# A DLRM tower on one core: another order behind the last gather, evictions shared with VectorE, and indices loaded between two tables

## The chip, the core and the metric

The kernel runs on one core of one Trainium2 chip (trn2). The time is the device time of one execution in microseconds (us); lower is better. The engines are TensorE (PE, with its weight loads, PEld), VectorE (DVE), ScalarE (ACT), GpSimd (POOL) and SyncE (SP, which here only issues DMAs).

## The reference

For each of 2048 samples there are one dense vector `x` of 128 numbers and 26 embedding rows of 128 numbers, one from each of 26 tables. The 27 vectors are multiplied pairwise, and the 351 products with `x` go through a small MLP:

```python
e = stack([tbl_f[ids[:, f]] for f in range(26)], axis=1)      # 2048 x 26 x 128
combined = concatenate([x[:, None, :], e], axis=1)            # 27 vectors a sample
inter = einsum('bfd,bgd->bfg', combined, combined)[:, IU0, IU1]   # 351 pairs i < j
h = concatenate([x, inter, x], axis=1)                        # 607 columns
h = maximum(h @ W_top1 + b_top1, 0)                           # 607 -> 512
h = maximum(h @ W_top2 + b_top2, 0)                           # 512 -> 256
y = h @ W_top3                                                # 256 -> 1
```

## The kernel before, in words

The batch is cut into 16 tiles of 128 samples; two tiles make a chunk. The order of work is one list of events, written by `schedule()` (L118); each engine walks through the same list and does its own part of each event, with semaphores between the engines. PE therefore works strictly in the order of the list.

**Embedding rows.** Eighteen tables are gathered: GpSimd issues one indirect DMA of 128 rows for each table and tile (L374), 18 in a tile and 288 in all. A tile's 18 gathers make five units (4, 4, 4, 3, 3 tables). PE transposes a unit into one PSUM bank (`unit`, L387), and ScalarE copies it into `emb` (`take_unit`, L484). After unit 4 of a tile ScalarE also places `x` (L489). The other eight, small tables lie in SBUF, split into a high and a low half, and a row is picked by matmuls with a one-hot matrix (`pick`, L418; four matmuls each, 34 picks for a chunk). VectorE builds the one-hot matrices four picks ahead from the indices in `ids_sb` (`build_one_hot`, L572); ScalarE casts a table to its high half (L542), and VectorE subtracts to get the low half (`split_table`, L578). At the start VectorE first builds four one-hot matrices and then splits the first two tables.

**Pairs.** PE multiplies groups of four samples with themselves (`gram_batch`, L402; 8 batches of 4 matmuls a tile), and ScalarE evicts each batch to `gram` (L503). The products are in the wrong layout for the MLP, so they take a trip through memory: eight DMAs write them to a scratch (four large "own" parts, L258, and four small "wrapped" parts, L259), and three DMAs read them back as `raw_pairs` (L294). The wrapped parts are needed only by the parts 1 and 2 of the three. VectorE splits each part in high and low (`split_pairs`, L595 and L597).

**MLP.** A plain fp32 matmul has two entries in the trace, one on the split pairs has one. So layer one has four sums of 11 entries (2 on `x`, 9 on pairs), layer two has two sums (16 entries for both), and layer three has one sum of 4. The sums alternate between the two banks of `mlp_ps`, and ScalarE evicts each of them (L529, L533, L536). A span q is a chunk for q up to 6, and one tile for q = 7 (tile 14) and q = 8 (tile 15).

**The fillers.** `filler(t)` (L105) lists what PE does between the units of tile t: at even t two picks, then the Gram batches of tile t-1, then the other picks; at odd t a pick, the Gram batches of t-1, the MLP of span (t-3)/2 and picks. At t = 15 there are no picks left. Behind the last unit (tile 15, unit 4) come the Gram batches of tile 15, the event `write`, and then the whole MLP of span 7 and of span 8, one after the other.

**Queues.** At an even t the SP queue runs `load_x`, two loads of picked indices (`load_ids`, L273), the eight scratch writes and three reads of a chunk (`bounce`, L301 on), a store of results, and then at the odd t the next `load_x` and two `load_ids`. The last tile's eight writes are shared: SP issues those of two members, ScalarE's queue those of the other two, and ScalarE waits in its own order until they are issued. SP then waits for all eight, and issues the three reads.

## Time and profile before

| | us |
|---|---|
| median of three runs | 407.78 |
| lowest and highest of them | 406.82, 408.72 |
| the profiled execution | 406.76 |
| its span in the trace | 404.9 |
| PE busy | 370.7 (92%) |
| PEld busy | 351.2 (87%) |
| POOL busy | 277.3 (68%) |
| DVE busy | 198.2 (49%) |
| ACT busy | 167.2 (41%) |

The span runs from the first to the last instruction of the trace; the execution's own time is 1.9 us longer. Durations below come from this one execution. The mean granted clock of PE was 0.979 of full speed. Its two levels are 2.4 GHz (1.00) and 1.2 GHz (0.50).

### The profile page before, as it was taken

The page shows a single profiled execution, that of the slowest core. Times are in us where ns is not written, and L with a number is a line of the kernel's source. Part 1 is how long each engine was busy: PE and PEld are TensorE (multiplying, and loading weights), DVE is VectorE, ACT ScalarE, POOL GpSimd, SP SyncE. Part 2 cuts the span into 40 slices and gives each one's busy share as a digit, 9 for nine tenths or more (in the row PEclk, how much of TensorE's full clock was granted, in tenths as well). Part 3 has the DMA queues.
Part 4 walks back from the last instruction along what each step waited for, and adds up shares of the span by engine and source line. Part 5 has one row for each costly group of instructions (what it writes and reads, how often), then busy time and mean ns, then how long its engine had stood idle before and what let it go on. Part 6 is the DMA issues. An engine that isn't in the chain of part 4 may idle for free.

```text
span 404.9 us, 7375 instructions
## 1 busy us (share of the span) xinstructions
PE 370.7 (92%) x2976; PEld 351.2 (87%) x2976; DVE 198.2 (49%) x338; ACT 167.2 (41%) x360; POOL 277.3 (68%) x292
## 2 busy tenths in 40 slices
PE   0777999799999999999999999999999999898787
PEld 0677998799999989999999989999999989896776
DVE  1899693431668063922576163913385164601010
ACT  3261626163443436253435335353535335353322
POOL 5777777777777777777777777777777777772000
PEclk9998999699999999999999999999999999999969
DMA  8688526762285225652265428632475323633210
GB/s 207 263 292 221 87 79 102 171 116 80 64 154 152 97 53 117 166 135 58 72 167 134 96 56 131 167 112 55 78 174 127 89 62 90 159 75 75 35 29 2
DMA packets 62571, 46.55 MB, mean 115 GB/s; under 512 B 41845, under 2 KB 56405, under 8 KB 62538
## 3 DMA queue, kind: packets, MB, share of 16 engines
q1 hardware_dynamic: 51194, 26.88, 29.9%
q0 software_dynamic: 9216, 18.89, 17.2%
q10 hardware_dynamic: 2128, 0.31, 0.5%
q8 instruction: 24, 0.39, 0.4%
q14 instruction: 9, 0.07, 0.1%
HBM read 38.69 MB, written 7.36 MB: 114 GB/s over the span
## 4 chain that ended last, share of the span: by engine, by line
PE 60%; POOL 21%; issue 8%; DMA 7%; ACT 2%; ACTq 1%
POOL rows L374 21%; PE mlp_ps L458 20%; PE turn_ps L418 19%; PE gram_ps L402 16%; DMA rows<-tbl,index 6%; PE unit_ps L387 5%; ACT emb L484 1%; ACTq L258 1%; ACTq L259 0%; ACT emb L517 0%; DMA index<-gathered_ids 0%; ACT hidden L529 0%; ACT hidden L533 0%; ACT emb L489 0%; ACT gram L503 0%
## 5 line engine op out<-in xcount | busy, mean ns | idle before, releaser
L374 POOL DMA_INDIRECT rows<-tbl,index x288 | 277.1, 962 | 89.8 <-issue 85.4
L572 DVE TENSOR_TENSOR one_hot<-ids_sb,row_ps 128x512 fp32r<-128x512 int32 x272 | 166.8, 679 | 150.0 <-PE turn_ps L418 144.4
L418 PE MATMUL turn_ps<-one_hot,halves 128*128 128x256 f32 x1088 | 157.0, 297 | 6.9 <-DVE one_hot L572 5.4
L418 PEld LDWEIGHTS turn_ps<-one_hot,halves 128*128 128x128 f32 x1088 | 142.7, 196 | 10.4 <-DVE one_hot L572 6.0
L402 PE MATMUL gram_ps<-emb 128*108 128x108 f32 x1024 | 106.6, 262 | 5.3 <-ACT emb L489 4.4
L402 PEld LDWEIGHTS gram_ps<-emb 128*108 128x108 f32 x1024 | 102.5, 174 | 7.9 <-ACT emb L484 6.9
L503 ACT COPY gram<-gram_ps 108x432 f32<-108x432 f32 x128 | 66.5, 519 | 46.2 <-PE gram_ps L402 41.2
L484 ACT COPY emb<-unit_ps 128x512 f32<-128x512 f32 (+1 forms) x80 | 43.7, 547 | 77.9 <-PE unit_ps L387 74.8
L387 PE MATMUL unit_ps<-eye_sb,rows 128*128 128x128 f32 x288 | 46.7, 281 | 14.2 <-DMA rows<-tbl,index 14.0
L387 PEld LDWEIGHTS unit_ps<-eye_sb,rows 128*128 128x128 f32 x288 | 34.1, 144 | 19.4 <-issue 13.5
L458 PE MATMUL mlp_ps<-pairs,wp 117*128 117x256 f32 (+1 forms) x324 | 50.4, 301 | 0.0
L458 PEld LDWEIGHTS mlp_ps<-pairs,wp 117*128 117x128 f32 x324 | 43.5, 196 | 1.2
L458 PE MATMUL mlp_ps<-hidden,w_sb 128*128 128x256 f32 (+3 forms) x180 | 40.6, 369 | 3.0 <-ACT hidden L529 1.5
L517 ACT COPY emb<-turn_ps 128x256 f32<-128x256 f32 x64 | 20.8, 379 | 39.6 <-PE turn_ps L418 39.6
L458 PEld LDWEIGHTS mlp_ps<-hidden,w_sb 128*128 128x128 f32 (+1 forms) x180 | 27.7, 180 | 9.2 <-ACT hidden L533 2.3
L529 ACT ACTIVATE hidden<-mlp_ps,b_sb 128x256 f32<-128x256 f32 (+1 forms) x36 | 16.1, 451 | 36.3 <-PE mlp_ps L458 30.4
L595 DVE CAST pairs<-raw_pairs 117x256 fp32r<-117x256 f32 (+1 forms) x27 | 8.4, 312 | 39.7 <-DMA raw_pairs<-last_scratch 32.7
L458 PE MATMUL mlp_ps<-x_mlp,wx_sb 128*128 128x256 f32 (+1 forms) x72 | 20.7, 369 | 3.1 <-ACT hidden L529 3.1
L533 ACT ACTIVATE hidden<-mlp_ps,b_sb 128x256 f32<-128x256 f32 (+1 forms) x18 | 8.2, 453 | 15.6 <-PE mlp_ps L458 15.6
L458 PEld LDWEIGHTS mlp_ps<-x_mlp,wx_sb 128*128 128x128 f32 x72 | 11.3, 195 | 3.5 <-ACT hidden L529 3.3
L597 DVE TENSOR_TENSOR pairs<-raw_pairs,pairs 117x256 fp32r<-117x256 f32 (+1 forms) x27 | 10.7, 397 | 0.9
L536 ACT COPY hidden<-mlp_ps 1x256 f32<-1x256 f32 (+1 forms) x9 | 3.0, 339 | 15.8 <-PE mlp_ps L458 15.8
(14 smaller groups left out, 28.9 us busy)
## 6 DMA issues: line engine op xcount, KB each, us to landing
ids_sb<-picked_ids SPq DMA_DIRECT2D x32, 256.0 KB, 6.7
gram_scratch<-gram SPq DMA_DIRECT2D x28, 182.2 KB
rows<-tbl,index POOLq DMA_INDIRECT x288
gram<-tbl SPq DMA_DIRECT2D x6, 512.0 KB, 6.9
raw_pairs<-gram_scratch SPq DMA_DIRECT2D x21, 117.0 KB
emb<-tbl SPq DMA_DIRECT2D x2, 640.0 KB, 14.5
gram_scratch<-gram SPq DMA_DIRECT2D x28, 42.2 KB
x_tile<-x_t SPq DMA_DIRECT2D x16, 64.0 KB
```

What stands on the lines that cost most here:

```text
L374: nc.gpsimd.indirect_dma_start(out=rows[:, n % ROW_SLOTS, a, :], out_offset=None, in_=tables[f], in_offset=bass.IndirectOffsetOnAxis(ap=in ...
L387: last = nc.tensor.transpose(unit_ps[:, a * TILE:(a + 1) * TILE], rows[:, n % ROW_SLOTS, a, :], eye_sb[:, :])
L402: last = nc.tensor.matmul(gram_ps[n % 2][0:GROUP_COLS, a * GROUP_COLS:(a + 1) * GROUP_COLS], group, group, start=True, stop=True)
L418: last = nc.tensor.matmul(turn_ps[(NT * c + turn) % 2][:, a * CHUNK:(a + 1) * CHUNK], halves[:, half, at:at + DIM], one_hot[:, (PICKS * c ...
L458: last = nc.tensor.matmul(o, lhs, rhs, start=(k == 0 and i == 0), stop=(k == LAST_K[acc] and i == len(pieces) - 1))
L484: nc.scalar.copy(emb_place(t, PLACE[UNITS[u][0]], size), unit_ps[:, 0:size * TILE].rearrange("d (f q s) -> d f q s", f=size, s=MEMBERS)).t ...
L503: nc.scalar.copy(to[0:GROUP_COLS, :, :, q0:q0 + BATCH_GROUPS], gram_ps[n % 2][0:GROUP_COLS, 0:BATCH_GROUPS * GROUP_COLS].rearrange("r (q g ...
L517: last = nc.scalar.copy(emb_place(CHUNK_TILES * c + j, place, size), src[:, :, j])
L529: nc.scalar.activation(h1[:, acc, 0:n], src[:, 0:n], ACT.Relu, bias=b1_sb[:, acc:acc + 1]).then_inc(mlp_taken, 1)
L572: nc.vector.tensor_tensor(one_hot[:, i % RING, 0:size], ids_sb[:, slot, 0:size], row_ps[:, at:at + 1].broadcast_to([P, size]), ALU.is_equa ...
L595: nc.vector.tensor_copy(high, whole).then_inc(pairs_high, 1)
L597: nc.vector.tensor_tensor(pairs[:, 1, k, col:col + n], whole, high.bitcast(F32), ALU.subtract).then_inc(pairs_split, 1)
```

## The change

It has four parts.

1. At the start the SP queue loads a turn's indices behind the first of its two tables and not behind both. VectorE splits the first two tables before it builds its first one-hot matrices.
2. At even tiles four picks stand ahead of the Gram batches, where two stood.
3. Behind the last gather: layer three of span 6 moves from before the last unit to behind the Gram batches of tile 15. VectorE evicts it, and all sums of span 7. The `x` part of span 8's layer one moves ahead of span 7's layer two. The rest of span 8's layer one goes by parts (part 0 for all four sums, then part 1, then part 2), into four open sums in four PSUM banks that are free by then. Of span 8's sums ScalarE evicts layer one's 0 and 2, layer two's first and the results; VectorE evicts the other three.
4. The last tile's own parts are written before its wrapped parts. Part 0 is read when the own parts have landed. SP reads parts 0 and 2, and ScalarE's queue reads part 1.

`y_row` moves for the last three spans to a free place in `emb`, so that a store holds up no eviction.

```diff
 def filler(t):
-        return picks[:2] + gram + picks[2:]
+        return picks[:4] + gram + picks[4:]
...
+    if t == TILES - 1:
+        return split + gram + one + two
     return picks[:1] + split + gram + one + picks[1:3] + two + picks[3:] + three
...
     out += [("gram", TILES - 1, b) for b in range(GRAM_BATCHES)] + [("write",)]
-    for q in range(LAST_Q, LAST_Q + 2):
-        out += [("pairs", q, k) for k in range(PAIR_TILES)] + sum(layers(q), [])
-    return out
+    one, two, three = layers(LAST_Q)
+    out += layers(LAST_Q - 1)[2] + [("pairs", LAST_Q, k) for k in range(PAIR_TILES)] + one
+    out += [("dense",)] + two + three
+    for k in range(PAIR_TILES):
+        out += [("pairs", LAST_Q + 1, k), ("sums", k)]
+    return out + sum(layers(LAST_Q + 1)[1:], [])
...
+        last_sums = [bank[:, 0:TILE] for bank in [unit_ps, row_bank] + turn_ps]
...
+        def write_last(engine, members):
+            engine.wait_ge(gram_taken, GRAM_BATCHES * TILES)
+            for s in members:
+                write_own(engine, last_gram[1], last_scratch[1], s, own_out)
+            for s in members:
+                write_wrapped(engine, last_gram[1], last_scratch[1], s, wrapped_out)
+
+        def read_last(engine, k):
+            engine.wait_ge(own_out, 16 * MEMBERS)
+            if k > 0:
+                engine.wait_ge(wrapped_out, 16 * MEMBERS)
+            engine.wait_ge(pairs_in[k], 16 * CHUNKS)
+            read_part(engine, last_scratch[1], GROUPS, TILE, k)
...
             for turn in range(NT):
-                for n in turn_tables(turn):
+                first, *more = turn_tables(turn)
+                load_table(first)
+                load_ids(0, turn)
+                for n in more:
                     load_table(n)
-                load_ids(0, turn)
...
-            bounce_tile(1)
-            store(LAST_Q)
-            store(LAST_Q + 1)
+            write_last(sp, range(2))
+            read_last(sp, 0)
+            read_last(sp, 2)
+            for q in range(LAST_Q - 1, LAST_Q + 2):
+                store(q)
...
+                elif k == 0 and q == LAST_Q and acc >= 1:
+                    pe.wait_ge(mid_taken, 1 + before)
...
+            def last_dense():
+                for acc in range(H1_TILES):
+                    (lhs, rhs), = products(LAST_Q + 1, acc, 0)
+                    nc.tensor.matmul(last_sums[acc], lhs, rhs, start=True, stop=False)
+
+            def last_part(k):
+                pe.wait_ge(pairs_split, PAIR_TILES * (LAST_Q + 1) + k + 1)
+                for acc in range(H1_TILES):
+                    pieces = products(LAST_Q + 1, acc, k + 1)
+                    for i, (lhs, rhs) in enumerate(pieces):
+                        last = nc.tensor.matmul(last_sums[acc], lhs, rhs, start=False,
+                                                stop=(k == PAIR_TILES - 1 and i == len(pieces) - 1))
+                    if k == PAIR_TILES - 1:
+                        last.then_inc(sums_ready, 1)
...
         def _(act):
...
                 elif kind == "write":
-                    act.wait_ge(gram_taken, GRAM_BATCHES * TILES)
-                    write_members(act, last_gram[1], last_scratch[1], range(2, MEMBERS), last_out)
+                    write_last(act, range(2, MEMBERS))
+                elif kind == "dense":
+                    read_last(act, 1)
+                elif kind == "sums" and which[0] == PAIR_TILES - 1:
+                    take_last(0)
+                    take_last(2)
...
         def _(dve):
...
+            def take_mid(acc):
+                dve.wait_ge(mlp_ready, ACCS * LAST_Q + acc + 1)
+                src = mlp_ps[(ACCS * LAST_Q + acc) % 2][:, 0:TILE]
+                if acc < H1_TILES:
+                    relu(h1[:, acc, 0:TILE], src, b1_sb[:, acc:acc + 1]).then_inc(mid_taken, 1)
...
+            def take_results(q):
+                dve.wait_ge(mlp_ready, ACCS * (q + 1))
+                src = mlp_ps[(ACCS * (q + 1) - 1) % 2][0:1, 0:SPANS[q][1]]
+                nc.vector.tensor_copy(y_row(q), src).then_inc(mid_taken, 1)
...
-            for i in range(RING):
-                build_one_hot(i)
             for event in events:
...
+                elif event == ("unit", 0, 0):
+                    for i in range(RING):
+                        build_one_hot(i)
```

The lists of instructions below give each engine's program, not times; in them an fp32 matmul counts once. First PE around the last unit of rows (`unit_ps<-eye_sb,rows x3`), before:

```order
L387 MATMUL unit_ps<-eye_sb,rows 128x128 x3
L458 MATMUL mlp_ps<-hidden,w_sb 128x256 x4
L458 MATMUL mlp_ps<-hidden,w_sb 1x256 x2
L387 MATMUL unit_ps<-eye_sb,rows 128x128 x3
L402 MATMUL gram_ps<-emb 108x108 x32
L458 MATMUL mlp_ps<-x_mlp,wx_sb 128x128
L458 MATMUL mlp_ps<-pairs,wp 128x128 x9
```

and now:

```order
L430 MATMUL unit_ps<-eye_sb,rows 128x128 x3
L512 MATMUL mlp_ps<-hidden,w_sb 128x256 x5
L430 MATMUL unit_ps<-eye_sb,rows 128x128 x3
L445 MATMUL gram_ps<-emb 108x108 x32
L512 MATMUL mlp_ps<-hidden,w_sb 1x256 x2
L512 MATMUL mlp_ps<-x_mlp,wx_sb 128x128
L512 MATMUL mlp_ps<-pairs,wp 128x128 x9
```

Layer three of span 6 (`1x256`) stood ahead of the last unit and the 32 Gram matmuls, and now stands behind them.

PE behind the second sum of span 7's layer two, that is from its layer two on, before:

```order
L458 MATMUL mlp_ps<-hidden,w_sb 128x128 x8
L458 MATMUL mlp_ps<-hidden,w_sb 1x128 x2
L458 MATMUL mlp_ps<-x_mlp,wx_sb 128x128
L458 MATMUL mlp_ps<-pairs,wp 128x128 x9
L458 MATMUL mlp_ps<-x_mlp,wx_sb 128x128
L458 MATMUL mlp_ps<-pairs,wp 128x128 x9
```

and now, from the last pairs of span 7's layer one:

```order
L512 MATMUL mlp_ps<-pairs,wp 128x128 x9
L524 MATMUL unit_ps<-x_mlp,wx_sb 128x128
L524 MATMUL row_bank<-x_mlp,wx_sb 128x128
L524 MATMUL turn_ps<-x_mlp,wx_sb 128x128 x2
L512 MATMUL mlp_ps<-hidden,w_sb 128x128 x8
L512 MATMUL mlp_ps<-hidden,w_sb 1x128 x2
L531 MATMUL unit_ps<-pairs,wp 128x128 x3
L531 MATMUL row_bank<-pairs,wp 128x128 x3
L531 MATMUL turn_ps<-pairs,wp 128x128 x6
L531 MATMUL unit_ps<-pairs,wp 128x128 x3
L531 MATMUL row_bank<-pairs,wp 128x128 x3
L531 MATMUL turn_ps<-pairs,wp 128x128 x6
L531 MATMUL unit_ps<-pairs,wp 128x128 x3
```

The four `x_mlp` matmuls now stand ahead of span 7's layer two, and the pairs of span 8 come in rounds over four banks.

VectorE in the same place, before:

```order
L595 CAST pairs<-raw_pairs 117x256
L597 TENSOR_TENSOR pairs<-raw_pairs,pairs 117x256
L595 CAST pairs<-raw_pairs 117x128
L597 TENSOR_TENSOR pairs<-raw_pairs,pairs 117x128
L595 CAST pairs<-raw_pairs 117x128
L597 TENSOR_TENSOR pairs<-raw_pairs,pairs 117x128
```

and now:

```order
L692 CAST pairs<-raw_pairs 117x256
L694 TENSOR_TENSOR pairs<-raw_pairs,pairs 117x256
L715 COPY emb<-mlp_ps 1x256
L692 CAST pairs<-raw_pairs 117x128
L694 TENSOR_TENSOR pairs<-raw_pairs,pairs 117x128
L692 CAST pairs<-raw_pairs 117x128
L694 TENSOR_TENSOR pairs<-raw_pairs,pairs 117x128
```

The copy of span 6's results (`emb<-mlp_ps 1x256`) now stands ahead of the splits of span 7's pairs.

PE at tile 4, one of the even tiles, before:

```order
L387 MATMUL unit_ps<-eye_sb,rows 128x128 x3
L418 MATMUL turn_ps<-one_hot,halves 128x256 x8
L402 MATMUL gram_ps<-emb 108x108 x16
L387 MATMUL unit_ps<-eye_sb,rows 128x128 x4
L402 MATMUL gram_ps<-emb 108x108 x16
L418 MATMUL turn_ps<-one_hot,halves 128x256 x4
L387 MATMUL unit_ps<-eye_sb,rows 128x128 x4
L418 MATMUL turn_ps<-one_hot,halves 128x256 x32
```

and now:

```order
L430 MATMUL unit_ps<-eye_sb,rows 128x128 x3
L461 MATMUL turn_ps<-one_hot,halves 128x256 x16
L445 MATMUL gram_ps<-emb 108x108 x12
L430 MATMUL unit_ps<-eye_sb,rows 128x128 x4
L445 MATMUL gram_ps<-emb 108x108 x16
L430 MATMUL unit_ps<-eye_sb,rows 128x128 x4
L445 MATMUL gram_ps<-emb 108x108 x4
L461 MATMUL turn_ps<-one_hot,halves 128x256 x28
```

The last Gram batch now stands behind two more picks (eight matmuls) and one more unit.

## Rows read from the trace of the kernel before

**Rows 1.** The page, sections 4 and 5: chain by engine, and the gathers' group.
```profile
PE 60%; POOL 21%; issue 8%; DMA 7%; ACT 2%; ACTq 1%
...
L374 POOL DMA_INDIRECT rows<-tbl,index x288 | 277.1, 962 | 89.8 <-issue 85.4
```

**Rows 2.** Timeline: start us, length us, engine line operation, [idle before <-releaser].
```profile
73.08 1.12 PE L387 MATMUL unit_ps<-eye_sb,rows 128*128 128x128 f32 x4 [3.19 <-DMA rows<-tbl,index]
...
272.11 0.42 PEld L387 LDWEIGHTS unit_ps<-eye_sb,rows 128*128 128x128 f32 x4 [0.77 <-DMA rows<-tbl,index]
```

**Rows 3.** Timeline of GpSimd, three of its 288 gathers.
```profile
30.21 2.01 POOL L374 DMA_INDIRECT rows<-tbl,index  x1 [0.31 <-issue]
...
263.14 0.97 POOL L374 DMA_INDIRECT rows<-tbl,index  x1 [0.30 <-issue]
...
366.39 0.94 POOL L374 DMA_INDIRECT rows<-tbl,index  x1 [0.31 <-issue]
```

**Rows 4.** Timeline of the SP queue in tile 11: indices for the picked tables.
```profile
262.56 1.03 SPq L273 DMA_DIRECT2D ids_sb<-picked_ids  x2
```

**Rows 5.** Timeline of the start: ScalarE and VectorE.
```profile
13.46 1.04 ACT L542 CAST halves<-gram 128x1024 fp32r<-128x1024 f32 x1 [0.35 <-DMA gram<-tbl]
...
15.80 2.35 DVE L578 TENSOR_TENSOR halves<-gram,halves 128x1024 fp32r<-128x1024 f32 x2
...
18.07 4.86 DVE L572 TENSOR_TENSOR one_hot<-ids_sb,row_ps 128x512 fp32r<-128x512 int32 x8
...
29.91 2.88 DVE L578 TENSOR_TENSOR halves<-emb,halves 128x1280 fp32r<-128x1280 f32 x2
```

**Rows 6.** Timeline around the last unit of rows.
```profile
370.27 0.23 DVE L595 CAST pairs<-raw_pairs 117x128 fp32r<-117x128 f32 x1 [15.01 <-DMA raw_pairs<-last_scratch]
...
370.53 0.29 DVE L597 TENSOR_TENSOR pairs<-raw_pairs,pairs 117x128 fp32r<-117x128 f32 x1
...
370.84 1.02 PE L458 MATMUL mlp_ps<-hidden,w_sb 128*1 128x256 f32 x4 [0.56 <-ACT hidden L533]
...
371.80 0.55 PE L387 MATMUL unit_ps<-eye_sb,rows 128*128 128x128 f32 x3
```

**Rows 7.** The chain of waits from the last Gram batches: start us, length us, what.
```profile
373.16 6.60 PE gram_ps L402 x64
...
385.31 4.08 PE mlp_ps L458 x22
...
389.83 3.63 PE mlp_ps L458 x16
...
393.90 5.67 PE mlp_ps L458 x48
...
400.02 2.07 PE mlp_ps L458 x16
...
402.53 0.61 PE mlp_ps L458 x4
```

**Rows 8.** Timeline: weight loads of the last tile's first layer.
```profile
394.43 0.30 PEld L458 LDWEIGHTS mlp_ps<-x_mlp,wx_sb 128*128 128x128 f32 x2 [0.22 <-issue]
...
394.65 1.08 PEld L458 LDWEIGHTS mlp_ps<-pairs,wp 117*128 117x128 f32 x9
...
395.65 0.30 PEld L458 LDWEIGHTS mlp_ps<-x_mlp,wx_sb 128*128 128x128 f32 x2
```

**Rows 9.** Timeline: the last tile's trip through memory.
```profile
380.33 1.63 ACTq L258 DMA_DIRECT2D last_scratch<-gram  x1
...
386.79 2.46 SPq L294 DMA_DIRECT2D raw_pairs<-last_scratch  x3
...
389.33 0.23 DVE L595 CAST pairs<-raw_pairs 117x128 fp32r<-117x128 f32 x1 [16.77 <-DMA raw_pairs<-last_scratch]
```

**Rows 10.** Windows A:B: us, busy of each engine (count), granted clock, DMA share, GB/s.
```profile
72.00:74.00 2.00, 0.92 (x5) 0.92 (x6) 0.00 (x0) 0.00 (x0) 1.39 (x3) 0.57 0.73 171
...
387.00:388.00 1.00, 1.00 (x7) 1.00 (x7) 0.00 (x0) 0.37 (x1) 0.00 (x0) 0.50 0.00 0
```

152 lines of the change are left out of this document (109 added, 43 removed).

## Prediction

> **What bounds the kernel now.** I read the page first, then the chain of waits, then who waits for gathers, then the tail instruction by instruction. The chain is PE for 60% of the span and GpSimd for 21% [rows 1]. The GpSimd share lies at the start: it ends with the gathers of tile 2's third unit, for which PE sat idle 3.19 us until 73.08 [rows 2]. From there to the end the chain runs on PE.
>
> PE is not far ahead of the gathers, though. GpSimd takes 962 ns for one, and 85.4 us in all lie between them as issue [rows 1]; (277.1 + 85.4) / 288 makes 1.26 us each, which no edit here changes. In tile 11 the last gather of the second unit ends at 263.14 + 0.97 = 264.11 [rows 3], and PE's weight load still waits for it until 272.11 [rows 2]: 8.0 us to land, beside two loads of indices issued at 262.56 [rows 4]. The last gather of all ends at 366.39 + 0.94 = 367.33 [rows 3], and PE takes it at 371.80 [rows 6], without a wait, 4.5 us later. So the middle of the kernel is held from two sides, and only the tail is PE's own.
>
> The tail is serial. Call the end of the last Gram matmul G; before it is 373.16 + 6.60 = 379.76 [rows 7]. The last layer three ends at 402.53 + 0.61 = 403.14, which is G + 23.38 [rows 7]. Only a small copy and a store follow, and they stay.
>
> **Ahead of G.** Layer three of span 6 leaves the path there. Its four entries wait 0.56 us for ScalarE's eviction, and 371.80 - 370.84 = 0.96 us later the last unit follows [rows 6]: 1.52 us. What is late next is that unit's gather; it must land 3.0 us behind its end (370.28 against 367.33) instead of 4.5. The indices' loads that made it 8.0 in tile 11 don't exist in tile 15, so I take it as landed. G comes 1.52 us sooner.
>
> **Behind G, before.** From G to the layer three of span 7 at 393.90 are 14.14 us. At the full clock this work is short: a sum of layer one is 394.65 - 394.43 = 0.22 us for `x` and 395.65 - 394.65 = 1.00 us for nine pairs [rows 8], four are 4.88; layer two is 2.07; each layer adds 0.45 us until its last sum is evicted (399.57 to 400.02, 402.09 to 402.53) [rows 7]. That is 4.88 + 0.14 of pipeline + 2.07 + 0.90 = 7.99. The other 6.15 us are two things. ScalarE issues its four writes from 380.33 on [rows 9], and the evictions stand behind them in its order: PE restarts only at 385.31 [rows 7]. And after that idle time the granted clock is 0.50, the lower of the two levels [rows 10]: 22 entries take 4.08 us against 2.58, and layer two 3.63 against 2.07 [rows 7], 3.06 us in all. About 3.1 are left for the wait.
>
> **Behind G, now.** All times are from G.
> - Layer three of span 6 comes first: 1.02 us [rows 6].
> - VectorE copies its results, and the three splits of span 7's pairs stand behind this copy in its order. Before, they were over by then. For a VectorE copy of 256 from PSUM there is no row. From below the 128-column cast is 0.23 us [rows 6]; from above a one-hot of 512 columns, which also reads PSUM, is 4.86 / 8 = 0.61 [rows 5]. I take 0.45 with the handshake: 1.47. A split is 370.53 + 0.29 - 370.27 = 0.55 us [rows 6], three end at 3.12. PE does the first sum's pairs as they come, its last three 0.33 us later: 3.45. Without this new wait it would be 2.2, so it costs 1.2 us, in pieces of under 0.8.
> - Three more sums, 3.66 (7.11), the four `x` parts of span 8, 0.88 (7.99), and layer two, 2.07 (10.06). VectorE's evictions hide behind them. A VectorE eviction of 128 columns is again without a row; it is no less than 0.15 (0.61 less three quarters) and I take it no more than 0.45. With the handshake I use 0.40, near ScalarE's 0.45: 10.46. Layer three 0.61 (11.07), the copy 0.40, the first split of span 8, 0.55: 12.02.
> - 36 pair entries at 0.111 make 4.00, with 0.15 of pipeline 16.17. The splits of parts 1 and 2 hide behind part 0, which is 1.33.
> - Eviction 0.40, layer two 2.07, eviction 0.40, layer three 0.61: 19.65.
>
> So the tail is 23.38 - 19.65 = 3.73 us shorter. The last tile's data must be there at 11.47. Before, the first read starts 386.79 - 380.33 = 6.46 us after the first write, and the first split 2.54 us after that [rows 9]. Even if nothing of part 4 of the change worked, that is at about 0.57 + 6.46 + 2.54 = 9.6. So the own parts first, the early read and the second queue earn nothing here; they only widen a cover of 1.9 us.
>
> The Trainium skill says ("DMA: Bandwidth & Descriptors", Issuing engines are not separate DMA queues) that a second issuing engine saves only the time to issue. By it, too, the read on ScalarE's queue would be worth one issue of three at most, and in my sum it is worth nothing.
>
> **The start.** VectorE is busy without a gap from the splits at 15.80 to those that end at 29.91 + 2.88 [rows 5]. It could be earlier there: the indices land one table sooner and six one-hots in a row follow the first splits. But the fourth table now stands behind a second 256 KB load, and ScalarE's cast of it at 13.46 already waits for it [rows 5]. With a delay between nothing and 1.5 us, the splits end at 16.7 to 18.2 instead of 18.15: a gain of 0 to 1.5, and I take 0.9. All of it runs into the wait at 73.08 [rows 2], unless the DMAs that delay this gather also come sooner, since the SP queue is released by PE's progress.
>
> **Even tiles.** Two more picks and one more unit ahead of the last Gram batch make the scratch writes later by about 1.4 us (eight pick entries 0.96, a unit 0.44). PE does the same work, so the order itself costs nothing. But the SP queue goes straight from writes and reads to the next indices [rows 4], and the gathers at odd tiles land beside these. There PE waited already, 0.77 us in tile 11 [rows 2]. 0.9 sooner and 1.4 later nearly cancel. I put start and middle together at 0, with ends of -1.5 and +1.5 us.
>
> **Sum.** -1.52 - 3.73 = -5.25 us, against 406.76 of the profiled execution: 401.5. This execution was a fast one; the middle of it and the three runs is 407.3, and from there the forecast is 402.0. The median of the three alone (407.78) would give 402.5.
>
> **Rivals.**
> - A, more: the start's 0.9 us carries through, and VectorE's evictions are near 0.15 us, three times 0.2 less. 402.0 - 0.9 - 0.6 = 400.5. For it: PE has 4.5 us to the last gather. Against: the 8.0 us landing in tile 11. Chance 0.20.
> - B, the clock: the tail stays at the lower level for as long as before, because PE idles several times. 3.06 us come back: 405.1. For it: every stretch at 0.50 here follows an idle time [rows 10]. Against: those were 3.1 and 3.19 us, mine are under 0.8 each, and span 8 has waits of 0.45 without a fall. Chance 0.08.
> - C, half given back: gathers land later at odd tiles, and PE waits 0.5 to 1 us in a few, or GpSimd itself is later. 402.0 + 2 = 404.0. Of the latter: one gather took 2.01 us instead of 0.94 while VectorE split a table from 29.91 on [rows 3, 5]. If each of the four pairs of splits hit so, GpSimd's end moves by up to 2 us. Chance 0.14.
> - D, slower: the later index loads make the gathers of two odd tiles as late as at 73.08. Each is a wait of some 2.7 us more and then the lower clock, at 3.06 us: two are 11.5, giving 413.5; the gain is gone from the first (407.8). [...] Against: the largest wait after 73.08 is 0.77. Chance 0.05, and 0.02 for one stall alone.
>
> On C the Trainium skill ("SBUF — State Buffer", SBUF: two separate sides) says that a VectorE operation with two SBUF inputs and GpSimd exclude each other on a shared port. By that rule the eight splits, now earlier, meet other gathers; that is the 2.01 us row, and the rule changes which gathers are long, not how many.
>
> **How the numbers follow.** The forecast (401 to 403.3) has 0.51. The range of 8 in 10 goes from 399.8, a little below A, to 405.3, past B and C; D and a part of A stay out. A measurement of this kernel tells 0.5% (2.0 us) from no change: faster means below 405.7. Forecast, A and C are faster, and B mostly (0.07): 0.92, of which I take off 0.04 for what I haven't thought of. Within 0.5%: 0.08. Slower: 0.04.
>
> **What would show it.** In the profile after, the last Gram matmul should end near 378.2; PE should stand no longer than 0.8 us at a time behind it, at a clock of 1.00 throughout. ScalarE should show no eviction between G and the last tile's. The first cast of span 8's pairs should follow a PE result, not a DMA. Waits for gathers after the first 80 us should stay below 2 us in total. Wrong would be: a window at 0.50 behind G, a wait of VectorE for `last_scratch` in span 8, or a G later than 379.8.

## The result and the profile after

| | before | now |
|---|---|---|
| median of 20 runs, us | 407.95 | 406.07 |
| lowest and highest, us | 406.46, 414.52 | 400.51, 412.17 |
| profiled execution, us | 406.76 | 408.35 |
| its span, us | 404.9 | 405.1 |
| its mean granted clock | 0.979 | 0.979 |

The change makes the kernel faster: the ratio is 0.9906, with a 95% interval of 0.9878 to 0.9934. That is 404.1 us where before has 407.95, inside the range (399.8 to 405.3) and 2 us above the forecast of 402.0. The ratios here compare runs within 1.5% of each kernel's fastest, which leaves out 9 of the 20 runs of the changed kernel (all with a mean clock of 0.979 or less) and 2 of the 20 of before. Plain medians stand beside the ratios: here they give 406.07 / 407.95 = 0.995, and 406.07 lies above the range.

The profiled execution of the new kernel is not one of its quick ones, and so shows well where a part of the gain went. (Of its 408.35 us 3.2 lie outside the span of the trace, where before it was 1.9; this difference has no explanation here.) From its page, the chain by engine and the gathers' group, which answer to [rows 1]:

```profile
PE 51%; POOL 28%; issue 9%; DMA 9%; ACT 2%; DVE 1%
...
L417 POOL DMA_INDIRECT rows<-tbl,index x288 | 279.2, 969 | 89.9 <-issue 85.3
```

The 288 gathers take 279.2 us instead of 277.1, and GpSimd's share of the chain is 28% instead of 21%. In the timeline (start, length, engine, line, operation, and in brackets the idle time before it) PE's weight loads wait for gathers at four places, 7.0 us in all. Before had four too, but 4.9 us in all: 3.39 at 73.08 (3.19 for PE itself), 0.23 at 226.81, 0.77 at 272.11 and 0.55 at 317.19 [rows 2 has the two largest]. Two of the four places now:

```profile
74.04 0.42 PEld L430 LDWEIGHTS unit_ps<-eye_sb,rows 128*128 128x128 f32 x4 [2.08 <-DMA rows<-tbl,index]
...
319.75 0.42 PEld L430 LDWEIGHTS unit_ps<-eye_sb,rows 128*128 128x128 f32 x4 [1.77 <-DMA rows<-tbl,index]
...
368.61 0.94 POOL L417 DMA_INDIRECT rows<-tbl,index  x1 [0.30 <-issue]
```

(The other two waits are 1.37 us at 115.60 and 1.80 at 229.07.) The last gather starts at 368.61, 2.2 us later than the 366.39 of [rows 3]. The chain from the last Gram batches on, against [rows 7]:

```profile
373.87 6.59 PE gram_ps L445 x64
...
382.38 7.19 PE mlp_ps L512 x42
...
400.13 2.04 PE mlp_ps L512 x16
...
402.69 0.61 PE mlp_ps L512 x4
```

G, the end of the last Gram matmul, is 373.87 + 6.59 = 380.46, and the last layer three ends at 403.30, G + 22.84. Why this is not G + 19.65 is told by the windows (us, busy time and count of PE, PEld, DVE, ACT, POOL, then the granted clock):

```profile
380.00:385.00 5.00, 4.46 (x32) 3.34 (x31) 2.05 (x8) 0.77 (x2) 0.00 (x0) 1.00 0.39 57
385.00:386.00 1.00, 1.00 (x8) 1.00 (x7) 0.35 (x1) 0.00 (x0) 0.00 (x0) 0.59 0.95 112
386.00:391.00 5.00, 5.00 (x25) 5.00 (x25) 0.70 (x2) 0.00 (x0) 0.00 (x0) 0.50 0.23 48
391.00:392.00 1.00, 1.00 (x6) 1.00 (x6) 0.00 (x0) 0.00 (x0) 0.00 (x0) 0.50 0.00 0
392.00:393.00 1.00, 1.00 (x11) 1.00 (x10) 0.33 (x1) 0.00 (x0) 0.00 (x0) 1.00 0.00 0
```

The clock is at its lower level, 1.2 GHz, for 6.8 us, from 385.2 on, in which PE is busy throughout. Ahead of it, from G on, PE had been idle for 0.55 us at most; the timeline there, and the second such place, at 395.40:

```profile
381.45 0.41 DVE L715 COPY emb<-mlp_ps 1x256 f32<-1x256 f32 x1 [20.80 <-PE mlp_ps L512]
...
382.38 1.48 PE L512 MATMUL mlp_ps<-pairs,wp 117*128 117x128 f32 x9 [0.55 <-DVE pairs L694]
...
383.90 0.35 DVE L698 TENSOR_SCALAR hidden<-mlp_ps,b_sb 128x128 f32<-128x128 f32 x1 [0.65 <-PE mlp_ps L512]
...
395.40 0.55 PE L531 MATMUL unit_ps<-pairs,wp 117*128 117x128 f32 x3 [0.83 <-DVE pairs L694]
```

The two ends are told apart by four numbers. The last gather is 2.2 us later; G follows it 11.85 us behind instead of 13.37, so 1.5 us sooner; the tail is 3.8 us shorter as long as the clock holds (19.58 us, see the first experiment, against 23.38); and the clock gives back 22.84 - 19.58 = 3.26. From 403.14: + 2.2 - 1.5 - 3.8 + 3.26 = 403.3, the end that is seen. This is bookkeeping: it says where the two traces differ, and only the experiments can say why.

### The profile page after: what moved, and what is told of

It reads as the page before. It is cut to its first block, busy times and chain, and to the rows that moved or that the text cites. A ratio compares the mean times of both kernels' runs of the same rounds, so it can differ in the third digit from the quotient of the medians.

```text
span 405.1 us, 7376 instructions
## 1 busy us (share of the span) xinstructions
PE 369.9 (91%) x2976; PEld 351.3 (87%) x2976; DVE 201.4 (50%) x349; ACT 163.5 (40%) x349; POOL 279.4 (69%) x292
## 4 chain that ended last, share of the span: by engine, by line
PE 51%; POOL 28%; issue 9%; DMA 9%; ACT 2%; DVE 1%
POOL rows L417 28%; PE turn_ps L461 17%; PE mlp_ps L512 16%; PE gram_ps L445 13%; DMA rows<-tbl,index 8%; PE unit_ps L430 4%; ACT emb L594 1%; DMA index<-gathered_ids 0%; PE turn_ps L531 0%; ACT emb L561 0%; PE unit_ps L531 0%; PE row_bank L531 0%; ACT emb L566 0%; PE turn_ps L524 0%; DVE hidden L698 0%
## 5 line engine op out<-in xcount | busy, mean ns | idle before, releaser
L417 POOL DMA_INDIRECT rows<-tbl,index x288 | 279.2, 969 | 89.9 <-issue 85.3
L669 DVE TENSOR_TENSOR one_hot<-ids_sb,row_bank 128x512 fp32r<-128x512 int32 x272 | 166.2, 681 | 134.4 <-PE turn_ps L461 134.3
L461 PE MATMUL turn_ps<-one_hot,halves 128*128 128x256 f32 x1088 | 155.0, 297 | 7.7 <-DVE one_hot L669 7.6
L512 PE MATMUL mlp_ps<-pairs,wp 117*128 117x256 f32 (+1 forms) x288 | 46.5, 308 | 0.5 <-DVE pairs L694 0.5
L512 PEld LDWEIGHTS mlp_ps<-pairs,wp 117*128 117x128 f32 x288 | 40.0, 199 | 2.0 <-DVE pairs L694 0.7
L512 PE MATMUL mlp_ps<-hidden,w_sb 128*128 128x256 f32 (+3 forms) x180 | 39.3, 359 | 2.0 <-DVE hidden L698 1.0
L619 ACT ACTIVATE hidden<-mlp_ps,b_sb 128x256 f32<-128x256 f32 x28 | 13.3, 475 | 24.3 <-PE mlp_ps L512 24.3
L512 PE MATMUL mlp_ps<-x_mlp,wx_sb 128*128 128x256 f32 (+1 forms) x64 | 19.0, 378 | 0.0
L675 DVE TENSOR_TENSOR halves<-gram,halves 128x1024 fp32r<-128x1024 f32 x6 | 7.2, 1222 | 8.3 <-ACT halves L632 8.3
L512 PEld LDWEIGHTS mlp_ps<-x_mlp,wx_sb 128*128 128x128 f32 x64 | 10.1, 196 | 0.4 <-issue 0.4
## 6 DMA issues: line engine op xcount, KB each, us to landing
emb<-tbl SPq DMA_DIRECT2D x2, 640.0 KB, 14.1
```

What stands on the lines that cost most here:

```text
L417: nc.gpsimd.indirect_dma_start(out=rows[:, n % ROW_SLOTS, a, :], out_offset=None, in_=tables[f], in_offset=bass.IndirectOffsetOnAxis(ap=in ...
L461: last = nc.tensor.matmul(turn_ps[(NT * c + turn) % 2][:, a * CHUNK:(a + 1) * CHUNK], halves[:, half, at:at + DIM], one_hot[:, (PICKS * c ...
L512: last = nc.tensor.matmul(o, lhs, rhs, start=(k == 0 and i == 0), stop=(k == LAST_K[acc] and i == len(pieces) - 1))
L619: nc.scalar.activation(h1[:, acc, 0:n], src[:, 0:n], ACT.Relu, bias=b1_sb[:, acc:acc + 1]).then_inc(mlp_taken, 1)
L669: nc.vector.tensor_tensor(one_hot[:, i % RING, 0:size], ids_sb[:, slot, 0:size], row_ps[:, at:at + 1].broadcast_to([P, size]), ALU.is_equa ...
```

## The experiments

Line numbers of helpers differ a little between these kernels. "Last gather" is the start of GpSimd's last gather, and "end" the end of the last layer three; the last three columns are from one profiled execution each. "Low" marks those in which the clock fell to its lower level at some point between G and that end.

| what runs | ratio to before | 95% | median, us (runs) | last gather | G | end |
|---|---|---|---|---|---|---|
| before | 1 | - | 407.95 (20) | 366.39 | 379.76 | G + 23.38, low |
| the change | 0.9906 | 0.9878, 0.9934 | 406.07 (20) | 368.61 | 380.46 | G + 22.84, low |
| tail alone | 0.9891 | 0.9840, 0.9941 | 403.71 (6) | 365.00 | 377.20 | G + 19.58 |
| start as before | 0.9842 | 0.9802, 0.9882 | 404.50 (6) | 367.51 | 378.26 | G + 23.84, low |
| picks as before | 0.9941 | 0.9905, 0.9976 | 406.87 (12) | 366.08 | 378.41 | G + 22.83, low |
| new start alone | 1.0047 | 1.0017, 1.0076 | 410.61 (13) | 368.90 | 382.28 | G + 30.3, low |
| VectorE's new start order | 0.9893 | 0.9849, 0.9938 | 402.62 (6) | 366.23 | 378.32 | G + 19.6 |
| SP's new start order | 0.9879 | 0.9838, 0.9920 | 404.32 (6) | 367.06 | 378.78 | G + 23.84, low |
| reads as before | 0.9912 | 0.9877, 0.9947 | 405.81 (12) | 368.04 | 378.80 | G + 19.58 |
| span 7's splits early | 0.9794 | 0.9762, 0.9826 | 400.88 (6) | 366.05 | 377.65 | G + 18.51 |
| span 8's splits early | 0.9847 | 0.9808, 0.9886 | 402.03 (6) | 367.66 | 378.97 | G + 18.7 |
| both early | 0.9787 | 0.9756, 0.9818 | 400.19 (6) | 367.25 | 381.27 | G + 17.62 |
| all last writes on SP | 1.0060 | 1.0038, 1.0083 | 410.56 (6) | 366.37 | 380.33 | G + 26.4, low |
| one-input splits | 0.9762 | 0.9729, 0.9796 | 398.99 (6) | 364.50 | 378.57 | G + 17.76 |

The last gather doesn't fix G. With the new order ahead of G the distance between the two goes from 10.8 us (start as before, reads as before) to 14.1 (one-input splits). So a last gather that is 2 us later in one profile is not by itself 2 us of time.

**The tail alone.** The changed kernel, with the start and the picks of before.

```diff
-        return picks[:4] + gram + picks[4:]
+        return picks[:2] + gram + picks[2:]
...
-                first, *more = turn_tables(turn)
-                load_table(first)
-                load_ids(0, turn)
-                for n in more:
+                for n in turn_tables(turn):
                     load_table(n)
+                load_ids(0, turn)
...
+            for i in range(RING):
+                build_one_hot(i)
             for event in events:
...
-                elif event == ("unit", 0, 0):
-                    for i in range(RING):
-                        build_one_hot(i)
```

> The changed kernel with its start (part 1) and its even tiles (part 2) as before, so only parts 3 and 4. Theory 1 (the start costs: in the changed kernel GpSimd's last gather starts at 368.61 instead of 366.39, because four of VectorE's table splits now run singly and each meets a gather, and all of these 2.2 us reach the last Gram matmul): last gather near 366.4, end of the last Gram matmul near 378.2, ratio to the kernel before about 0.987, 1.5 to 2 us faster than the changed kernel. Theory 2 (the start is absorbed by the wait for gathers near 74 us, and the four picks ahead of the Gram batches cost instead): the same time here, so this run alone doesn't tell them apart, the next two do. Theory 3 (neither matters, the changed kernel loses its gain to the lower clock in the tail): no faster than the changed kernel, and windows at 0.50 behind the last Gram matmul.

It takes 0.9891. Its chain and windows, in an execution of 398.6 us in which the clock held:

```profile
370.61 6.59 PE gram_ps L443 x64
379.12 5.16 PE mlp_ps L510 x42
385.22 1.80 PE mlp_ps L510 x16
393.61 2.04 PE mlp_ps L510 x16
```
```profile
378.00:385.00 7.00, 6.46 (x53) 6.08 (x53) 3.10 (x11) 0.00 (x0) 0.00 (x0) 1.00 0.49 66
385.00:388.00 3.00, 2.56 (x22) 2.07 (x21) 0.70 (x2) 0.00 (x0) 0.00 (x0) 1.00 0.21 60
388.00:393.00 5.00, 4.17 (x37) 4.09 (x36) 1.92 (x8) 0.55 (x2) 0.00 (x0) 1.00 0.00 0
```

G is 377.20 and the last layer three ends at 396.78: 19.58 us, where the sum said 19.65. The same 42 entries take 5.16 us here and 7.19 in the changed kernel's profile; of the rows shown only the clock differs. What I had expected of the start's part did not come: the ratio is 0.15% under the change's, not 0.3 to 0.5%, and the last gather starts at 365.00 and not near 366.4.

**The start as before, four picks kept.** The edit is the one above without its first two lines.

```diff
-                first, *more = turn_tables(turn)
-                load_table(first)
-                load_ids(0, turn)
-                for n in more:
+                for n in turn_tables(turn):
                     load_table(n)
+                load_ids(0, turn)
...
+            for i in range(RING):
+                build_one_hot(i)
             for event in events:
...
-                elif event == ("unit", 0, 0):
-                    for i in range(RING):
-                        build_one_hot(i)
```

> The changed kernel with the start as before (one-hots first, indices behind both tables), four picks kept. Theory 1: last gather back at 366.4, time 2 us under the changed kernel (ratio about 0.986). Theory 2: no more than 0.5 us under it (ratio 0.990 or more), with waits for gathers at odd tiles as in the changed kernel (1.2 to 1.9 us each, four of them).

0.9842 against 0.9906 is 0.64% (2.6 us), but this pair alone says too much: the intervals just meet, and two other kernels with the old start, the tail alone (0.9891) and the reads as before (0.9912), lie close to the change. The mean of all 24 runs of these three is 404.6 us; that of all 32 runs of the change and of "picks as before", which have the new start, is 406.3. That is 1.7 us, or 0.4%, with a standard error of 0.8 us, and it takes the picks and the reads to be free. The last gather, too, missed its expectation: 367.51, not 366.4. In this kernel's profile the clock falls at another place. The timeline and the windows:

```profile
388.51 0.60 PE L510 MATMUL mlp_ps<-hidden,w_sb 128*1 128x128 f32 x4 [0.44 <-DVE hidden L696]
389.94 0.55 PE L529 MATMUL unit_ps<-pairs,wp 117*128 117x128 f32 x3 [0.83 <-DVE pairs L692]
```
```profile
388.00:390.00 2.00, 0.72 (x6) 0.31 (x5) 1.17 (x5) 0.00 (x0) 0.00 (x0) 1.00 0.01 2
...
391.00:392.00 1.00, 1.00 (x10) 1.00 (x9) 0.00 (x0) 0.00 (x0) 0.00 (x0) 0.78 0.00 0
392.00:402.00 10.00, 8.97 (x41) 8.10 (x40) 1.05 (x3) 1.10 (x3) 0.00 (x0) 0.51 0.00 0
```

PE works 0.72 of 2 us around layer three of span 7, in gaps of 0.44 and 0.83, and the whole last tile then runs at the lower level.

**Two picks, the new start kept.**

```diff
-        return picks[:4] + gram + picks[4:]
+        return picks[:2] + gram + picks[2:]
```

> The changed kernel with two picks ahead of the Gram batches again, the new start kept. Theory 1: the same time as the changed kernel within 0.7 us (ratio 0.989 to 0.992), last gather at 368.6, since GpSimd holds PE. Theory 2: 1 to 2 us faster than the changed kernel, and fewer waits of PE for gathers.

0.9941, so the four picks cost nothing; if anything they gain 0.35%, but the intervals overlap and the medians (406.87, 406.07) are as close. The last gather starts at 366.08 here, with the new start, where I had expected 368.6. The next experiment says why.

**The new start alone, in the kernel before.**

```diff
-                for n in turn_tables(turn):
+                first, *more = turn_tables(turn)
+                load_table(first)
+                load_ids(0, turn)
+                for n in more:
                     load_table(n)
-                load_ids(0, turn)
...
-            for i in range(RING):
-                build_one_hot(i)
             for event in events:
...
+                elif event == ("unit", 0, 0):
+                    for i in range(RING):
+                        build_one_hot(i)
```

> The kernel before with the new start alone (first indices between two tables, table splits ahead of the first one-hots). Theory 1: GpSimd's last gather 2.2 us later, near 368.6, and the time 1 to 2.2 us longer than before (ratio 1.003 to 1.005). My forecast on record (start between -1.5 and +1.5 us, taken as a gain of 0.9 that is absorbed): ratio 0.998 to 1.000. Theory 2: 1.000.

Slower by 0.47%, with the interval wholly above 1. This is the clearest sign that the start is a cost by itself. A part of it goes with the clock: at a mean clock of 0.975 five runs of this kernel average 409.7 us and five of before on the same chip 408.4, which leaves 1.3 us.

Two things change at the start. First, the splits come later and not sooner. The cast of the fourth table waits for a load that now stands behind the indices, and starts 3.9 us later than the 13.46 of [rows 5]; PE, which waits for VectorE's one-hots behind the splits, goes on 2.2 us later. First two rows of the changed kernel, then one of before:

```profile
17.39 1.04 ACT L632 CAST halves<-gram 128x1024 fp32r<-128x1024 f32 x1 [3.70 <-DMA gram<-tbl]
28.09 1.34 PE L461 MATMUL turn_ps<-one_hot,halves 128*128 128x256 f32 x8 [1.86 <-DVE one_hot L669]
```
```profile
25.86 1.33 PE L418 MATMUL turn_ps<-one_hot,halves 128*128 128x256 f32 x8 [2.13 <-DVE one_hot L572]
```

By 74 us PE waits for a gather in both kernels, and goes on at 74.05 and 73.08, so that a part of this delay is absorbed there.

Second, a split can hold up a gather, and most splits now come singly where before had them in pairs [rows 5]:

```profile
6.39 1.23 DVE L675 TENSOR_TENSOR halves<-gram,halves 128x1024 fp32r<-128x1024 f32 x1 [3.38 <-ACT halves L632]
6.79 1.64 POOL L417 DMA_INDIRECT rows<-tbl,index  x1 [0.30 <-issue]
...
15.01 1.22 DVE L675 TENSOR_TENSOR halves<-gram,halves 128x1024 fp32r<-128x1024 f32 x1
15.12 1.92 POOL L417 DMA_INDIRECT rows<-tbl,index  x1 [0.30 <-issue]
...
18.46 1.23 DVE L675 TENSOR_TENSOR halves<-gram,halves 128x1024 fp32r<-128x1024 f32 x1 [2.23 <-ACT halves L632]
18.60 1.90 POOL L417 DMA_INDIRECT rows<-tbl,index  x1 [0.30 <-issue]
```

Each of these gathers starts under a split and ends 0.81 us behind that split's end (8.43 - 7.62, 17.04 - 16.23, 20.50 - 19.69). So a single split of 1.2 us can cost a gather about 1.0 us (1.92 against 0.94). A pair costs little more: the gather held up by its first half lies over its second. Six groups of splits caught five gathers, with 1.64, 1.92, 1.90, 1.32 and 2.02 us, 4.1 above 5 x 0.94; before, four groups caught three (1.15, 1.74 and 2.01), 2.1 above. The difference is the 2.0 us of GpSimd.

How many are caught is a matter of luck, though. The kernel with the picks as before has the same six groups, but they catch three gathers. This one catches none, and the gather starts together with it:

```profile
18.26 1.26 DVE L675 TENSOR_TENSOR halves<-gram,halves 128x1024 fp32r<-128x1024 f32 x1 [2.37 <-ACT halves L632]
18.26 0.94 POOL L417 DMA_INDIRECT rows<-tbl,index  x1 [0.30 <-issue]
```

Counted the same way (gathers over 1.1 us in the first 36 us, but for the first of all), the excess is 2.8, 4.1 and 4.8 us in the three profiles with the new start, and 1.0 to 3.2, on average 2.1, in the eight with the old one and two-input splits. So single splits catch more on average, by 1.8 us. Whether this or the later splits are what reaches the end stays open, since no run has the one without the other.

**Each half of the new start.** First VectorE's order with SP's old one, then SP's with VectorE's old one, both in the changed kernel.

```diff
-                first, *more = turn_tables(turn)
-                load_table(first)
-                load_ids(0, turn)
-                for n in more:
+                for n in turn_tables(turn):
                     load_table(n)
+                load_ids(0, turn)
```

> The changed kernel with the SP queue's old order at the start (indices behind both tables), VectorE's new order kept (table splits ahead of the first one-hots). Theory 1a (the SP order is to blame: it puts 256 KB of indices ahead of each second table, so the fourth table is cast at 17.4 instead of 13.5 us and the splits come one by one, each beside a gather): GpSimd's last gather near 366.3 and the time as with the whole old start, ratio near 0.984. Theory 1b (VectorE's order is to blame): last gather near 368, ratio near 0.990.

```diff
+            for i in range(RING):
+                build_one_hot(i)
             for event in events:
...
-                elif event == ("unit", 0, 0):
-                    for i in range(RING):
-                        build_one_hot(i)
```

> The changed kernel with VectorE's old order at the start (four one-hots ahead of the first table splits), the SP queue's new order kept. Theory 1a: last gather near 368 and ratio near 0.990, the fourth table still cast near 17.4 us. Theory 1b: last gather near 366.3, ratio near 0.984.

0.9893 and 0.9879 can't be told from each other, nor from the 0.9882 that the three kernels with the old start have on average. With VectorE's order alone the splits stay in four pairs, with SP's alone two of eight are single, with both four are; the excess of the gathers is 2.3 us in both, as with the old start. That fits a cost made by both together, but neither of my expectations (one half is to blame, the other free) was met in the ratios, and it stays open.

**The reads as before** (on the kernel with the old start): each member's wrapped part behind its own part, all reads on SP and behind all writes.

```diff
             for s in members:
                 write_own(engine, last_gram[1], last_scratch[1], s, own_out)
-            for s in members:
                 write_wrapped(engine, last_gram[1], last_scratch[1], s, wrapped_out)
...
             engine.wait_ge(own_out, 16 * MEMBERS)
-            if k > 0:
-                engine.wait_ge(wrapped_out, 16 * MEMBERS)
+            engine.wait_ge(wrapped_out, 16 * MEMBERS)
...
             read_last(sp, 0)
+            read_last(sp, 1)
             read_last(sp, 2)
...
-                elif kind == "dense":
-                    read_last(act, 1)
```

> The changed kernel with the old start and without part 4: member by member as before, all three reads behind all eight writes, all on the SP queue. My forecast on record: part 4 earns nothing, the time is that of the changed kernel with the old start (ratio 0.984, within 0.3%), and VectorE's first cast of span 8's pairs still follows its copy of span 7's results. The rival (the new write order and the second queue carry a part of the gain): the first cast waits for last_scratch, and the time is 1 to 2 us longer.

The timeline:

```profile
386.02 2.59 SPq L289 DMA_DIRECT2D raw_pairs<-last_scratch  x3
...
389.69 0.28 DVE L704 COPY emb<-mlp_ps 1x128 f32<-1x128 f32 x1 [0.69 <-PE mlp_ps L509]
389.90 0.20 DVE L687 CAST pairs<-raw_pairs 117x128 fp32r<-117x128 f32 x1
```

The three reads go out as one, and the first cast still follows the copy and not a DMA; G to the end is 19.58 us again. In the tail, part 4 earns nothing. The ratio (0.9912 against 0.9842, intervals that just meet; expected was 0.984 within 0.3%) would give it 0.7%; no row of the two tails accounts for this. The means of all runs, 405.0 and 404.5 us, are 0.15% apart, and with the clock's spread (401 to 410 us within this one kernel) I leave it open.

**Splits ahead of the result copies.** The two stretches in which PE waits on VectorE's copy and splits go: span 7's splits are made during the last Gram batches, span 8's behind layer two of span 7. First both (again with the old start):

```diff
-    out += layers(LAST_Q - 1)[2] + [("pairs", LAST_Q, k) for k in range(PAIR_TILES)] + one
-    out += [("dense",)] + two + three
+    out += [("pairs", LAST_Q, k) for k in range(PAIR_TILES)] + layers(LAST_Q - 1)[2] + one
+    out += [("dense",)] + two + [("pairs", LAST_Q + 1, k) for k in range(PAIR_TILES)] + three
     for k in range(PAIR_TILES):
-        out += [("pairs", LAST_Q + 1, k), ("sums", k)]
+        out += [("sums", k)]
```

> The changed kernel with the old start, and with VectorE's splits of span 7's pairs ahead of its copy of span 6's results, and those of span 8's pairs ahead of its copy of span 7's results. Theory of the sum: PE no longer waits behind layer three of span 6 (1.2 us) and of span 7 (0.4 + 0.55 us), so the last layer three ends at 19.6 - 2.1 = 17.5 us behind the last Gram matmul at the full clock. Theory of the clock (the lower clock in the tail comes from these two thin stretches of PE, though each is only 0.6 to 0.9 us idle): besides this the profile shows no window at 0.50 before the last layer two, and the runs scatter less; ratio near 0.977. If the clock falls for another reason: a window at 0.50 in the tail as in the other profiles, ratio near 0.980.

This is the best version that computes the whole reference: 0.9787. From 0.9842 to it is another 0.55%, with intervals that overlap by a little; the medians are 4.3 us apart (404.50, 400.19), of which the shorter work is 1.96. Its windows behind G:

```profile
381.00:387.00 6.00, 6.00 (x50) 5.19 (x49) 1.47 (x4) 0.58 (x2) 0.00 (x0) 1.00 0.51 70
387.00:392.00 5.00, 4.56 (x40) 4.08 (x40) 2.36 (x9) 0.00 (x0) 0.00 (x0) 1.00 0.20 44
392.00:399.00 7.00, 5.85 (x49) 5.23 (x48) 1.38 (x5) 1.19 (x4) 0.00 (x0) 1.00 0.01 2
```

G is 381.27 and the end 398.89, 17.62 us. Part 4's reads are now needed: the second cast waits 0.18 us for a DMA. No run has these splits with the old reads. My estimate from two rows: reads at G + 7.2, as in the kernel above, and 2.5 us to the first split, as before the change, make G + 9.8, where the first cast here starts at G + 9.1. Then only the first of the two places:

```diff
-    out += layers(LAST_Q - 1)[2] + [("pairs", LAST_Q, k) for k in range(PAIR_TILES)] + one
+    out += [("pairs", LAST_Q, k) for k in range(PAIR_TILES)] + layers(LAST_Q - 1)[2] + one
```

> The changed kernel with the old start, and only span 7's splits moved ahead of VectorE's copy of span 6's results; the second thin stretch of PE, behind layer three of span 7, stays. The sum: the last layer three ends 1.1 us sooner behind the last Gram matmul than with both stretches, 18.5 us at the full clock. If the first stretch is what lowers the clock in the tail: no fall behind span 7's first layer, and few runs at a mean clock under 0.985. If each stretch can do it: falls of the kind that start 2 to 5 us behind the second stretch remain, in a part of the runs; ratio near 0.982.

And only the second:

```diff
-    out += [("dense",)] + two + three
+    out += [("dense",)] + two + [("pairs", LAST_Q + 1, k) for k in range(PAIR_TILES)] + three
```

> The changed kernel with the old start, and only span 8's splits moved ahead of VectorE's copy of span 7's results; the first thin stretch stays. The sum: 0.95 us sooner, the last layer three at 18.6 us behind the last Gram matmul at the full clock. If each stretch can lower the clock: falls some 5 us behind the last Gram matmul in a part of the runs; ratio near 0.983.

Each shortens the tail by its own share (19.58 to 18.51 and to 18.7; both give 17.62). In the profiles with both stretches the clock fell in four of seven, at one of two places: 4.7 us behind G (the change, picks as before), after the first stretch, or 13.3 and 13.4 us behind G (start as before, SP's new start order), after the second. In the four profiles with one stretch or none it held until the last layer three was over. The runs without a profile show it in their mean clock. Runs at 0.987 or more are 24 of 68 over the seven kernels with the new tail and both stretches, 8 of 12 with one stretch left, and 12 of 12 with none (these six and the six one-input runs below). The runs of the changed kernel show what that is worth: at 0.987 they take 401.9 to 403.6 us, at 0.979 404.9 to 408.4, at 0.958 412.

**All last writes on SP, in the kernel before**, to take away the wait of ScalarE's evictions alone.

```diff
-                elif kind == "write":
-                    act.wait_ge(gram_taken, GRAM_BATCHES * TILES)
-                    write_members(act, last_gram[1], last_scratch[1], range(2, MEMBERS), last_out)
...
-                write_members(sp, last_gram[j], last_scratch[j], range(2) if j else range(MEMBERS),
+                write_members(sp, last_gram[j], last_scratch[j], range(MEMBERS),
```

> The kernel before with one edit: the last tile's eight writes are all issued by the SP queue, none by ScalarE's. The prediction's reading (ScalarE's four issues held its evictions for 3.1 us, and the lower clock that cost 3.06 us more came after this idle time): PE goes on at once behind the last Gram matmul, the 14.14 us from there to span 7's layer three become 8 to 9 us; the reads start later, 7.3 us or more behind the first write, but their data lie ready before PE needs them at about 11 us; time 3 to 5 us under the kernel before, ratio 0.988 to 0.993. The rival (the evictions wait for something else, or the clock falls anyway): the stall stays, or windows at 0.50 remain and the ratio is 0.995 or more.

The gain did not come: 1.0060. The timeline:

```profile
386.74 0.81 SPq L259 DMA_DIRECT2D last_scratch<-gram  x1
...
388.16 0.60 PE L458 MATMUL mlp_ps<-hidden,w_sb 128*1 128x128 f32 x4 [0.46 <-ACT hidden L533]
...
388.94 2.46 SPq L294 DMA_DIRECT2D raw_pairs<-last_scratch  x3
...
391.46 0.23 DVE L592 CAST pairs<-raw_pairs 117x128 fp32r<-117x128 f32 x1 [18.63 <-DMA raw_pairs<-last_scratch]
...
392.07 2.44 PE L458 MATMUL mlp_ps<-pairs,wp 117*128 117x128 f32 x9 [2.88 <-DVE pairs L594]
```
```profile
392.00:404.00 12.00, 11.48 (x51) 11.19 (x52) 1.05 (x5) 1.47 (x4) 0.00 (x0) 0.50 0.02 6
```

The wait for ScalarE itself did go: from G at 380.33, layer three of span 7 starts at G + 7.8 instead of G + 14.1. But eight issues of some 0.8 us on one queue put the reads at 388.94, 8.0 us behind the first write instead of 6.46 [rows 9]. PE now waits 2.88 us for the last tile's data, and everything behind runs at the lower clock. That is the 3.1 us idle time and the lower clock of before over again, at another place. So the issue time of a queue counts once the work that covers it is gone. In the change the writes are on two queues and other work stands in the gap; which of the two matters more was not run.

**One-input splits**, on the version with both splits early. The table subtraction reads one PSUM column in place of the table, so the low halves are not the reference's; length and count stay.

```diff
-                nc.vector.tensor_tensor(table_half(1, n), raw_tables[n],
+                nc.vector.tensor_tensor(table_half(1, n), row_ps[:, 0:1].broadcast_to([P, PARTS_OF[PICKED[n]] * DIM]),
                                         table_half(0, n).bitcast(F32), ALU.subtract).then_inc(low_split, 1)
```

> The kernel with both splits early, but the eight table subtractions take a PSUM column in place of the table in SBUF; this leaves the low halves of the picked tables wrong. The operation has the same length and one SBUF input instead of two. If two SBUF inputs are what makes a gather beside it long: no gather over 1.3 us at the start, the last gather starts near 364.2 (288 at 1.25), and the time falls by 1 to 2 us against 0.979, to about 0.975. If the lengthening has another cause (the DMA queue, the load at the start): gathers of 1.7 to 2.0 us stay, the last one near 366 to 368.

Splits and a gather beside one, and the gathers' group, first of this kernel and then of the one with both splits early:

```profile
15.71 2.35 DVE L673 TENSOR_TENSOR halves<-row_bank,halves 128x1024 fp32r<-128x1024 f32 x2
...
30.34 2.88 DVE L673 TENSOR_TENSOR halves<-row_bank,halves 128x1280 fp32r<-128x1280 f32 x2
30.51 0.94 POOL L415 DMA_INDIRECT rows<-tbl,index  x1 [0.30 <-issue]
...
L415 POOL DMA_INDIRECT rows<-tbl,index x288 | 275.1, 955 | 89.9 <-issue 85.0
```
```profile
L415 POOL DMA_INDIRECT rows<-tbl,index x288 | 278.0, 965 | 89.7 <-issue 86.2
```

A gather that starts under such a split takes 0.94 us, as any other. Between the first gather and 36 us none takes over 1.1 us, where each of the 13 other profiles has two to six that do; all gathers take 2.9 us less and the last one starts 2.75 us sooner. So it is the second SBUF input of the subtraction that lengthens them. The Trainium skill ("SBUF — State Buffer", SBUF: two separate sides) says that a VectorE operation with two SBUF inputs and a GpSimd operation that reads SBUF shut each other out for a whole instruction; this pair of runs agrees. How much of GpSimd's 2.75 us reaches the end isn't settled: G is 2.7 us sooner in the one profile of each, the medians are 1.2 us apart, and the ratios 0.25%, within the intervals.

## Why the prediction was right, and where it was not

**What bounds the kernel.** That the tail is PE's own and serial held. The warning that the middle is held from two sides fits the four waits for gathers in the profile. Two of the three signs of being wrong that the prediction names came up there: windows at 0.50 behind G, and G at 380.46, later than 379.8. Also, the waits for gathers after the first 80 us are 4.9 us, where it allowed 2. The third sign, a wait for `last_scratch` in span 8, did not come up.

**Ahead of G, 1.52 us.** Right. In the profile the last unit starts at 372.53 with no idle time behind layer two, where before had layer three and its wait between, 1.52 us. That the 11.85 us from the last gather's start to G, in place of 13.37, give the same 1.52 is luck, since this distance varies by 3 us from kernel to kernel.

**Behind G, 19.65 us.** Right in its parts, at the full clock. VectorE's unknown evictions came out at 0.35 us and 0.41 for the copy of 256, 0.40 and 0.45 taken with the handshake; PE waits 0.55 and 0.83 us on the splits, within what the sum had (1.2 us in pieces, and 0.40 + 0.55). The second was thus never "under 0.8" in the sum itself. The four forecasts for the tail (19.65, 18.5, 18.6 and 17.5) were met within 0.12 us by 19.58, 18.51, 18.7 and 17.62.

**"The own parts first, the early read and the second queue earn nothing here."** Borne out by the trace of the reads as before, with the 0.7% in the ratios left open. With both splits early the cover is used up: there the second cast waits for its DMA.

**"I put start and middle together at 0."** This step failed at its start. The new start costs 0.47% by itself (1.9 us) and about 0.4% in the change, at or just past the end of +1.5 us. The term that was wrong is the delay of the fourth table, "between nothing and 1.5 us", from which the splits were to end at 16.7 to 18.2: its cast starts at 17.39 instead of 13.46, 3.9 us later, and the split ends at 18.46 + 1.23 = 19.69 in place of 18.15, so that a gain of 0 to 1.5 us became a loss of 1.5. (The other two profiles with the new start have 19.52 and 19.54.) GpSimd was left to rival C, which named the other mechanism (splits over gathers, up to 2 us) and had 0.14. The sentence on the rule, "the rule changes which gathers are long, not how many", did not hold on average: splits that come singly catch more gathers than splits in pairs. The picks' half of the step was right.

**The clock.** "Against: those were 3.1 and 3.19 us, mine are under 0.8 each" also failed. The idle times were nearly as forecast, and the clock still fell in four of the seven profiles with this tail. Rival B (0.08) was thus true in a good part of the executions, by 3.26 us in the profile where it said 3.06.

**The sum.** The forecast was -5.25 us; 0.9906 is -3.8. Of the three versions with the old start, 0.9842 is -6.4 with an interval of -4.8 to -8.1 us, the tail alone -4.4 (-2.4 to -6.5), and the reads as before -3.6 (-2.2 to -5.0). The first two hold the -5.25 of the sum, the third just misses it; together they are -4.8. So the mechanism was right for the tail, and its size at the full clock; the start took back some 1.5 to 2 us, and the clock spreads the runs from 400.5 to 412.2 us. That the result lies in the range is in part luck: a cost of the start and a fall of the clock, both put at nothing, are covered by the margin of the range only when the ratio is used; the plain median, 406.07, is outside it.

## What to carry to other kernels

Count for every operation with two SBUF inputs that VectorE makes beside indirect gathers how many gathers it can catch, and keep such operations in pairs or let one input come from PSUM. In a serial tail, remove PE's short waits on small evictions also where each is under 1 us: here they were 1.96 us of work time, and the medians fell by 4.3. And when a wait is taken away, look at what it had covered: with the writes on one queue the time came back as a wait for data.

## What the runs showed that I had not expected

- The granted clock fell to 0.50 although from G on PE had not been idle for more than 0.55 us at a time (the change, from 385.2 on) or 0.83 us (the start as before, from 391.6 on). It does so in some executions of one kernel and not in others; what decides it stays open.
- A gather that starts under a single two-input split ends 0.81 us behind it, so that one 1.2 us operation can cost nearly as much as a pair of 2.35 us; one that starts with the split or ahead of it is not held up.
- ScalarE's eviction of 128 columns takes 0.37 us and VectorE's 0.35: moving them to VectorE makes none of them faster. What it gives is that they don't stand behind ScalarE's four writes, which are issued from 381.04 to 385.31 in the changed kernel.
